# Order of row transposes and weight loads ahead of the paired experts

### What is the reference?

```python
probs = softmax(einsum('ntd,ed->nte', x, gate_w))
g, m = top_k(probs.transpose(0, 2, 1), k)
xin = x[batch_idx, m]
h = einsum('nekd,edf->nekf', xin, w1)
h = gelu(h, approximate=False)
h = einsum('nekf,efd->nekd', h, w2)
out = zeros.at[batch_idx, m].add(g[..., None] * h)
```

### What does the change do?

SyncE queues the transposes of key (0, 1) ahead of weight group 14, and those of key (0, 0) ahead of weight group 15, where each pair stood behind its group before. The copies of the first token chunk of the next column (for columns 1 and 3) move from slot 13 to slot 14, and the second chunk stays in slot 14. Three semaphores that count VectorE's sums are merged into one that counts all three; their waits are adapted and stand at the same places.

```diff
-        SPLIT_AT, WORDS_AT, CHUNKS_AT = (10, 11), (12, 13), {13: (0,), 14: (1,), 15: (2, 3)}
+        SPLIT_AT, WORDS_AT, CHUNKS_AT = (10, 11), (12, 13), {14: (0, 1), 15: (2, 3)}
...
         def sp_experts(sp):
             for gg in range(2, G * len(PLAIN)):
+                if gg >= 4 * G - 2:
+                    for a in range(2):
+                        sp_turn(sp, (0, 4 * G - 1 - gg), a)
                 sp_weights(sp, gg)
                 if gg in (G, 3 * G):
                     for a in range(2):
                         sp_turn(sp, (gg // G,) if gg == G else (3,), a)
-                if gg >= 4 * G - 2:
-                    for a in range(2):
-                        sp_turn(sp, (0, 4 * G - 1 - gg), a)
...
-                    pool.wait_ge(s_Td, x)
+                    pool.wait_ge(s_Td, 3 * x)
...
-                        act.wait_ge(s_T1, x + 1)
+                        act.wait_ge(s_Td, 3 * x + 1)
...
-                        act.wait_ge(s_T2, x + 1)
+                        act.wait_ge(s_Td, 3 * x + 2)
...
-                        act.wait_ge(s_Td, x + 1)
+                        act.wait_ge(s_Td, 3 * (x + 1))
```

More of the change, by code:

```diff
@@ L1491, in xattn_expert_choice @@
         s_raw2 = [sem(f"s_raw2_{i}") for i in range(2)]
-        (s_prod, s_u1, s_c11, s_u2, s_u7, s_c22, s_c21, s_gelu, s_hid, s_sum, s_Wh, s_Wl, s_v2h, s_v2l, s_dn, s_ev, s_Ta, s_Tb, s_T1,
-         s_T2, s_Td, s_Th, s_Tl, s_scat) = (sem(f"s_{n}") for n in (
-             "prod u1 c11 u2 u7 c22 c21 gelu hid sum Wh Wl v2h v2l dn ev Ta Tb T1 T2 Td Th Tl scat").split())
+        (s_prod, s_u1, s_c11, s_u2, s_u7, s_c22, s_c21, s_gelu, s_hid, s_sum, s_Wh, s_Wl, s_v2h, s_v2l, s_dn, s_ev, s_Ta, s_Tb,
+         s_Td, s_Th, s_Tl, s_scat) = (sem(f"s_{n}") for n in (
+             "prod u1 c11 u2 u7 c22 c21 gelu hid sum Wh Wl v2h v2l dn ev Ta Tb Td Th Tl scat").split())
         s_rows = [sem(f"s_rows{b}") for b in range(B)]
@@ L1944, in t_sum @@
                 elif idx == TT1:
-                    nc.vector.tensor_tensor(Tf[:, TT1], x1, x0, ALU.subtract).then_inc(s_T1, 1)
+                    nc.vector.tensor_tensor(Tf[:, TT1], x1, x0, ALU.subtract).then_inc(s_Td, 1)
                 elif idx == TT2:
-                    dve.wait_ge(s_T1, x + 1)
-                    nc.vector.tensor_tensor(Tf[:, TT2], x1b, Tf[:, TT1], ALU.subtract).then_inc(s_T2, 1)
+                    dve.wait_ge(s_Td, 3 * x + 1)
+                    nc.vector.tensor_tensor(Tf[:, TT2], x1b, Tf[:, TT1], ALU.subtract).then_inc(s_Td, 1)
                 else:
-                    dve.wait_ge(s_T2, x + 1)
+                    dve.wait_ge(s_Td, 3 * x + 2)
                     nc.vector.tensor_tensor(Tf[:, TT4], x0b, Tf[:, TT2], ALU.subtract).then_inc(s_Td, 1)
```

### Where does the old version spend its time?

The page is one execution under the profiler, slowest core; times in us unless marked ns, Lnnn a source line. Parts: engine busy times, 40 slices in busy tenths (PEclk is TensorE's granted clock), DMA queues, the critical chain, the costliest instruction groups (busy, mean ns, idle before and its releaser), DMA issues.

```text
span 1665.7 us, 23177 instructions
## 1 busy us (share of the span) xinstructions
PE 1647.2 (99%) x8508; PEld 1407.7 (85%) x8508; DVE 1103.0 (66%) x1992; ACT 942.7 (57%) x2045; POOL 304.3 (18%) x364
## 2 busy tenths in 40 slices
PE   9999999999999999999999999999999999999997
PEld 9999999877888887888888888888888888888886
DVE  7555697877766648655775576558655855686663
ACT  5678777744332556456646654666466546654441
POOL 3233233111122110300140023003300320040002
PEclk9999999999999999999999999999999999999999
DMA  3243436354334473512451244234423432342004
GB/s 134 77 142 111 152 128 222 120 152 127 127 77 164 129 176 111 129 26 76 135 118 26 77 141 111 46 88 120 101 76 90 96 93 77 101 96 57 26 1 51
DMA packets 134917, 171.06 MB, mean 103 GB/s; under 512 B 62701, under 2 KB 63881, under 8 KB 134809
## 3 DMA queue, kind: packets, MB, share of 16 engines
q1 hardware_dynamic: 120441, 136.04, 25.9%
q0 software_dynamic: 14336, 33.56, 10.7%
q10 hardware_dynamic: 32, 0.03, 0.0%
HBM read 121.38 MB, written 33.55 MB: 93 GB/s over the span
## 4 chain that ended last, share of the span: by engine, by line
PE 94%; DMA 2%; ACT 2%; DVE 1%; issue 0%; POOL 0%; POOLq 0%; SPq 0%; ACTq 0%; DVEq 0%
PE ps L2218 10%; PE ps L2216 10%; PE ps L2217 10%; PE ps L2196 9%; PE ps L2195 9%; PE ps L2194 9%; PE ps L1229 4%; PE ps L1230 4%; PE ps L1231 4%; PE ps L2131 3%; PE ps L2118 3%; PE ps L2120 3%; PE ps L2119 3%; PE ps L2132 3%; PE ps L2133 3%; DMA turned_planes<-planes 1%
## 5 line engine op out<-in xcount | busy, mean ns | idle before, releaser
L2216 PE MATMUL ps<-v2h,hhS 128*128 128x512 f32 x768 | 298.8, 389 | 0.0
L2218 PE MATMUL ps<-v2h,hlS 128*128 128x512 f32 x768 | 298.8, 389 | 0.0
L2217 PE MATMUL ps<-v2l,hhS 128*128 128x512 f32 x768 | 298.8, 389 | 0.0
L2195 PE MATMUL ps<-Tl,Wh 128*128 128x512 f32 x672 | 261.4, 389 | 0.0
L2196 PE MATMUL ps<-Th,Wl 128*128 128x512 f32 x672 | 261.4, 389 | 0.0
L2194 PE MATMUL ps<-Th,Wh 128*128 128x512 f32 x672 | 261.4, 389 | 0.0
L1598 POOL DMA_INDIRECT out_dram<-YS,tok_idx x48 | 105.0, 2187 | 816.2 <-DVE YS L2027 805.0
L2027 DVE SCALAR_TENSOR_TENSOR YS<-ps,tok_gate,YS 128x512 f32<-128x512 f32 x144 | 106.4, 748 | 120.0 <-PE ps L2218 120.0
L1771 ACT ACTIVATE v2h<-w_raw 128x512 fp32r<-128x512 f32 x96 | 57.4, 622 | 215.7 <-PE ps L2218 215.7
L2217 PEld LDWEIGHTS ps<-v2l,hhS 128*128 128x128 f32 x768 | 144.2, 188 | 30.0
L2216 PEld LDWEIGHTS ps<-v2h,hhS 128*128 128x128 f32 x768 | 144.2, 188 | 29.9
(11 more groups left out here) (284 smaller groups left out, 3599.2 us busy)
## 6 DMA issues: line engine op xcount, KB each, us to landing
w_raw<-in_L_ffn_w_dram SPq DMA_DIRECT2D x80, 1024.0 KB, 7.2
XB<-in_x_dram SPq DMA_DIRECT2D x16, 512.0 KB, 4.1
XR<-in_x_dram SPq DMA_DIRECT2D x16, 512.0 KB, 6.3
out_dram<-X SPq DMA_DIRECT2D x16, 512.0 KB, 5.0
xn_rows<-XN SPq DMA_DIRECT2D x16, 512.0 KB, 5.3
w_raw<-in_L_xattn_Wq_dram SPq DMA_DIRECT2D x1, 1024.0 KB, 9.1
wo_sb<-in_L_xattn_Wo_dram SPq DMA_DIRECT2D x2, 512.0 KB, 11.5
w_raw<-in_L_xattn_Wk_dram SPq DMA_DIRECT2D x1, 768.0 KB, 6.0
```

Source lines behind the costliest of these rows:

```text
L2195: nc.tensor.matmul(ps[:, bank, :], wh, tl, start=False, stop=False, **go_on)
L2216: nc.tensor.matmul(ps[:, bank, :], th, wh, start=(t == 0), stop=False)
L2217: nc.tensor.matmul(ps[:, bank, :], th, wl, start=False, stop=False)
L2218: last = nc.tensor.matmul(ps[:, bank, :], tl, wh, start=False, stop=(t == GF - 1))
```

### How fast was the old version?

| what | before |
|---|---|
| median of 3 runs | 1667.96 us |
| lowest and highest | 1666.43 and 1668.12 us |
| the profiled execution's own time | 1667.86 us |
| its span in the profile | 1665.7 us |
| TensorE matmul busy | 1647.2 us (99%) |
| VectorE busy | 1103.0 us (66%) |
| ScalarE busy | 942.7 us (57%) |
| mean granted TensorE clock | 0.996 |

### What did the forecast say?

The prediction took TensorE to set the time. Removing 3.5 us of stall and 3.0 us of slow clock, 6.5 us, from 1668.0 gave 1661.5 us, between 1659.5 and 1665.5.

### What happened to the run time?

The edit hardly moved the run time (-0.42%).

The changed kernel takes 1659.71 us (median of 5 runs, 1659.07 to 1660.86) against 1667.62 us for the kernel before, run beside it (5 runs, 1664.38 to 1668.12). The ratio is 0.9958, with a 95% interval of 0.9944 to 0.9973: 7.9 us less. The profiled execution took 1659.64 us, with a span of 1657.4 us against 1665.7.

The account below looks back on a forecast made before the run.

Parts of the forecast that it names:

- The stall and its clock cost: Fourth plain column's last slots, 626 to 635 us: 3.5 us of idle TensorE plus 3.0 us of slow clock would go.
- The transposes land in about 5 us once they are ahead: SyncE's queue: each pair, queued ahead of its weight group, would land in about 5 us, where the chain showed 13.03 and 10.72.
- ScalarE gains 6 to 8 us at each pair: ScalarE's merging of halves: if transposes land in about 5 us, it gains 6 to 8 us at each of two pairs.
- The milder miss: Other traffic keeps the transposes near 10 us and part of the stall stays, about 1665 us; no chance of its own given.
- Half of one gain removes the stall: ScalarE's gelu before TensorE's stall was only 3.5 us late, so half of one pair's gain removes stall and slow stretch.
- The moved chunks count for zero: Next column's chunks move one slot, but two were in the column's last slot before and remain there: 0 us counted.
- The weight groups start 5 to 6 us later, and it stays hidden: Weight groups queued after the transposes start 5 to 6 us later, but are read over 20 us after their old start.
- The way to the slower side: SyncE, held by the split, releases a weight group too late: new stall of about 4 us plus slow clock, 1673 us; slower 0.04.

### Why was the prediction right in its main part, and where it missed?

The main cause of the gain is that a stall of TensorE and the slow clock behind it are gone. In the kernel before, TensorE idled for 3.5 us near 626 us, because ScalarE was late with a gelu. ScalarE was late because, before that gelu, it waited 6.9 and then 8.7 us for two pairs of DMA transposes, first that of key (0, 1), then that of key (0, 0). With the new order alone, and the chunks put back, the kernel took 1660.76 us against 1667.11, and TensorE had no such wait; from the load of weight group 13 to the end it took 1098.0 us in place of 1104.6. That is 6.6 us.

**The stall and its clock cost: right.** The prediction counted 3.5 us of idle TensorE and 3.0 us of slow clock, 6.5 us; the traces give 6.6. The clock had been 1.00, fell to 0.50 (1.2 GHz of 2.4) before the end of the idle time, stayed there for 5.9 us after the work resumed, and was back at 1.00 from then on. That 3.0 us is the clock's price has some luck in it, as it was read from one trace: with only the chunks moved, a stall of 3.9 us lost 1.6 us to the clock. The Trainium skill, "TensorE: Matmul & The Clock Gate", part 1, says that the default state is throttled and that activity releases it; this trace agrees, with matmuls at 0.43 us after the stall, 0.24 us ahead of it, and 0.23 us again from 635.7 us on.

**The transposes land in about 5 us once they are ahead: half wrong.** This was the step behind "ScalarE gains 6 to 8 us at each pair". It held for the second pair: 5.5 us on SyncE's queue in place of 11.1, and ScalarE's wait of 8.7 us went to nothing. The shorter transfer is 5.6 us of this. The pair also started 3.4 us earlier, counted from the load of group 13, and that is a gain that the prediction didn't name: before, its split was done at 611.6 us, but it stood behind group 15, which waited until 613.4 us for a free buffer, and so it started only at 614.4. It failed for the first pair, which took 12.2 us, so that ScalarE's wait only fell from 6.9 to 6.3 us. The weight group had hidden another neighbour: the scatter of the third column's rows, issued by GpSimd just before on another queue. With that scatter held until the pair had landed, the pair took 5.8 us and the wait was gone. The milder miss that the prediction named, other traffic that keeps the transposes near 10 us, thus came true for this pair, but no part of the stall stayed. The Trainium skill, "DMA: Bandwidth & Descriptors", on queues, rings and completion order, says that each DMA engine takes turns between its queues packet by packet. The trace agrees in so far as both queues had packets in the same stretch: from 588 to 592 us the scatter's took 67.8% of the engines' time and the transposes' 28.9%. No run here shows the turns themselves.

**Half of one gain removes the stall: right as a threshold, and it saved the sum.** The gelu was 3.5 us late. With only the second pair moved, ScalarE's wait of 8.7 us vanished, TensorE had no stall, and the kernel took 1660.90 us against 1667.11. With only the first pair moved, ScalarE gained 2.3 us, a stall of 1.3 us was left, and the kernel took 1662.05 us; 2.3 and 1.3 add up to the 3.5 us of lateness within 0.1 us. So the miss on the first pair cost the forecast nothing.

**The moved chunks count for zero: wrong by 1 us.** The prediction looked at where the last chunks stand, and these didn't move. But in slot 13, before the change, VectorE waited 2.1 us for ScalarE's copy of chunk 0, and behind that stood its part of a top-k round, for whose counts (`cnt`) TensorE waits; TensorE idled 0.76 us there, near 384 us. After the change VectorE does the round first. The stretch from weight group 5 to 6 took 25.34 to 25.35 us with the chunks moved and 26.30 to 26.33 us without, in the traces of all seven kernels measured. This wait stood in the profile before, in the list of TensorE's waits.

**The merged semaphores got no term: right.** With only the second pair moved, or only the chunks, the three semaphores stay apart, and the two stretches take the same time as in the whole change (1098.0 and 25.34 us).

**The weight groups start 5 to 6 us later, and it stays hidden: the size was off, the conclusion right.** Counted from the load of group 13, group 14 started 14.6 us later (41.1 us behind it in place of 26.5): 2.3 us until the first split was done, and 12.2 us for the slow first pair ahead of it. Group 15 started 3.2 us later. ScalarE has no wait for its data in the trace after. The way to the slower side, a weight group that comes too late, didn't occur. Its price in the prediction doesn't add up either: 4 us of stall and 3.0 us of slow clock on 1668.0 us are 1675, not 1673.

The forecast was 1661.5 us. The median is 1659.7 us, near the lower end of the range; 1 us of the difference is the chunks. The kernel before had a median of 1667.6 us beside it, 0.3 us below the one that the sum started from. The rest, about half a microsecond, is within the spread of the runs.

### What carries over to other kernels?

When an engine off the critical path makes the critical one wait, add up its earlier waits and compare the sum with how late it is: here 15.6 us of waits stood behind 3.5 us of lateness, so removing the second wait alone (8.7 us) was enough, and 2.3 us off the first left 1.3 us of stall. Before you expect the quiet duration of a transfer from moving it ahead of its neighbour on the same queue, look for traffic of other queues at that time. A wait of under 1 us in the bottleneck's list is a term of the sum when the change moves work on the engine that it names.

### What did the runs show of the hardware?

The cost of a stall isn't its length. After 1.3 us of idle TensorE the granted clock stayed at 1.00. After 3.5 and 3.9 us it fell to 0.50, in both cases shortly before the work resumed. And two stalls of nearly equal length cost different amounts: 3.5 us of idling had 5.9 us of half clock behind it (3.0 us lost), 3.9 us had 3.3 us behind it (1.6 us lost). What decides between these two was not tried. The runs of one kernel differ as well: of 16 runs of the kernel before, the fastest took 1664.07 us at a mean granted clock of 0.998 and the slowest 1669.07 us at 0.995.

The packets of DMA transposes took nearly twice as long when an adding scatter ran beside them (11.1 us on each DMA engine for 0.83 MB, against 6.2 us for 0.89 MB). How long the first pair took varied between kernels with the same order at this place: 12.2 us in the changed kernel, 10.4 us with the chunks put back and 10.5 us with the first pair alone ahead, one trace each. The chunks are moved in the first of these and not in the other two; whether that sets it was not tried.
